# Eight blocks through a two-product adapter: float32 first products that share quarters of W_down, a float32 first up product, other order of sums and scales

**Trace summary.** How to read it: one execution, slowest core, us unless ns; L and a number is a source line. 1 busy time by engine, 2 the same in 40 slices (tenths; PEclk the granted TensorE clock), 3 DMA queues, 4 the chain that set the end, 5 groups by cost and what they waited for, 6 DMA issues and landing times.

```text
span 136.1 us, 1625 instructions; the slowest of 8 cores (131.2 to 136.1 us)
## 1 busy us (share of the span) xinstructions
PE 101.2 (74%) x434; PEld 46.0 (34%) x434; DVE 88.9 (65%) x193; ACT 68.1 (50%) x95; POOL 46.8 (34%) x54
## 2 busy tenths in 40 slices
PE   0000599978988998956999998599999999995000
PEld 0000244423343453422344543344445445441000
DVE  0630694369979571099866699376999599359830
ACT  4003426599969955095499966392225242240000
POOL 4068797830373477100001000311031538210730
PEclk9999999999999999998699999999999999999855
DMA  3026999999999999999600000210003330700303
GB/s 23 9 75 229 303 300 311 345 359 342 315 367 341 347 321 371 309 354 319 240 10 5 2 0 0 111 43 5 0 0 154 154 156 5 303 7 0 154 0 154
DMA packets 5355, 23.29 MB, mean 171 GB/s; under 512 B 857, under 2 KB 857, under 8 KB 4194
## 3 DMA queue, kind: packets, MB, share of 16 engines
q0 software_dynamic: 5040, 23.07, 49.0%
q1 hardware_dynamic: 306, 0.11, 0.9%
HBM read 18.98 MB, written 4.19 MB: 170 GB/s over the span
## 4 chain that ended last, share of the span: by engine, by line
PE 47%; DVE 21%; ACT 7%; DMA 7%; issue 6%; another core or an unknown queue 4%; POOL 2%; DVEq 1%; POOLq 1%; SPq 0%
PE u_ps L954 19%; PE z_ps L942 13%; PE z_ps L925 10%; DVE weights L660 7%; DMA xT<-x,half_row_at 4%; ACT weights L400 4%; DMA const<-consts 2%; DVE hT L711 2%; DVE rows L755 2%; DVE rows L747 2%; PE u_ps L961 2%; ACT weights L404 2%; PE hT_ps L906 1%; ACT x L417 1%
## 5 line engine op out<-in xcount | busy, mean ns | idle before, releaser
L954 PE MATMUL u_ps<-weights,hT 128*128 (+1 forms) x192 | 43.9, 379 | 1.1 <-DVE weights L660 1.1
L942 PE MATMUL z_ps<-weights,x 128*128 (+1 forms) x144 | 34.2, 393 | 2.7 <-DVE x L680 2.7
L925 PE MATMUL z_ps<-stage,xT 128*128 128x512 f32 x32 | 16.6, 670 | 15.2 <-DMA xT<-x,half_row_at 15.2
L954 PEld LDWEIGHTS u_ps<-weights,hT 128*128 128x128 f16 x192 | 18.4, 98 | 22.4 <-issue 1.1
L942 PEld LDWEIGHTS z_ps<-weights,x 128*128 128x128 f16 x144 | 14.3, 100 | 20.0 <-issue 5.8
L316 POOL DMA_INDIRECT out<-rows,row_at x8 | 9.1, 1138 | 31.6 <-DVE rows L755 31.4
L312 POOL TENSOR_TENSOR norm<-norm,minus_half 128x1 f32<-128x1 f32 x8 | 6.4, 804 | 30.1 <-ACT norm L446 29.7
L443 ACT ACTIVATE spread<-rows,moments 128x1024 bf16<-128x1024 f32 x7 | 8.0, 1143 | 15.4 <-DVE moments L723 15.4
L400 ACT ACTIVATE weights<-stage 128x1024 bf16<-128x1024 f32 (+1 forms) x6 | 8.0, 1333 | 12.5 <-DMA stage<-w_down,quarter_at 10.0
L925 PEld LDWEIGHTS z_ps<-stage,xT 128*128 128x128 f32 x32 | 6.6, 216 | 22.5 <-issue 22.1
L755 DVE SCALAR_TENSOR_TENSOR rows<-rows,norm,gamma_beta_at 128x1024 f32<-128x1024 f32 x8 | 10.3, 1284 | 3.1 <-POOL norm L312 2.1
(11 more groups left out here) (102 smaller groups left out, 111.2 us busy)
## 6 DMA issues: line engine op xcount, KB each, us to landing
rows<-x,half_row_at POOLq DMA_INDIRECT x8, 15.0
out<-rows,row_at POOLq DMA_INDIRECT x8, 3.4
xT<-x,half_row_at POOLq DMA_INDIRECT x6, 16.8
rows<-biases SPq DMA_DIRECT2D x1, 54.0 KB
const<-consts SPq DMA_DIRECT2D x1, 47.5 KB, 3.2
stage<-w_down,quarter_at POOLq DMA_INDIRECT x2
weights<-w_up,up_half_at POOLq DMA_INDIRECT x2
weights<-w_down,down_half_at POOLq DMA_INDIRECT x2, 14.4
```

Source lines behind the costliest of these rows:

```text
L925: pe.matmul(z_ps[:, s % 2, :], transposed(s)[:, c * P:(c + 1) * P], staged(0, c * K, K), start=(c == 0), stop=False)
L942: pe.matmul(z_ps[:, s % 2, :], x16[:, s % 2, a, c * P:(c + 1) * P], w_at(rank[s], DOWN, w, c * K, K), start=(c == 0 and a == HI and w == H ...
L954: pe.matmul(u_ps[:, s % 2, n * BANK:(n + 1) * BANK], hT[:, s % HTRING, a, c, :], w_at(rank[s], UP, w, c * H + n * BANK, BANK), start=(c == ...
```

**Old kernel.**

| what | value |
|---|---|
| time, median of 3 runs | 140.84 us (139.27 to 147.13) |
| time of the profiled execution | 137.96 us |
| span of the profiled core (core 3, the slowest) | 136.1 us |
| instructions | 1625 |
| PE / DVE / ACT / POOL busy | 101.2 / 88.9 / 68.1 / 46.8 us |
| chain that ended last | PE 47%, DVE 21%, ACT 7%, DMA 7%, issue 6% |
| mean granted TensorE clock, cores 0 to 7 | 0.958 to 0.973 |

**Computes.**

```python
# x (64, 128, 1024) f32; itok_B_1_2 (64,) picks one of R = 3 roles for each sequence
h = einsum('bsh,bhk->bsk', x, W_down[role]) + b_down[role]      # H = 1024 -> K = 512
h = gelu(h)
u = einsum('bsk,bkh->bsh', h, W_up[role]) + b_up[role]          # K = 512 -> H = 1024
y = x + u
out = (y - mean(y)) * rsqrt(var(y) + 1e-5) * gamma[role] + beta[role]
```

**Change tried.**

- Down 0 and down 1 (float32) take turns: two chunks of H each on the first quarter of W_down, two each on the second, then four each. The loads of x for blocks 0 and 1 both stand ahead of the second quarter.
- Up 0 is float32 as well, from the staged W_up; block 0's h is only copied out of PSUM and neither scaled nor split.
- ScalarE runs gelu(0) ahead of most of the split of W_down. Its square of x of block 0 is gone, and VectorE takes a quarter of W_down and x of block 2.
- The sums over x are grouped (1, 2), (3, 4), (5), (6, 7), where they were (0, 1, 2), (3), (4), (5), (6, 7): nine totals, where there were ten. The totals stand at other places of TensorE's list.
- Down 2 and down 3 go by halves of H: the passes with the hi part of x, then the pass with its lo part, and each half waits only for its pieces of the weights; the rest of the down and up products is as it was. Blocks are counted from 0 here.
- VectorE's list has lo_h(4) ahead of scale_y(0) and finish(0), and prepare_z(4) directly behind prepare_z(3).

The diff, cut to its core:

```diff
...
 PASSES = ((HI, HI), (HI, LO), (LO, HI))
+PASSES_BY_X = ((HI, (HI, LO)), (LO, (HI,)))
 DOWN, UP = 0, 1
...
-X_GROUPS = ((0, 3), (3, 4), (4, 5), (5, 6), (6, 8))
-X_GROUP = [g for g, (first, end) in enumerate(X_GROUPS) for _ in range(first, end)]
-SUMS = ("b0", "w0", "x0", "w1", "w2", "x1", "x2", "w3", "x3", "x4")
+X_GROUPS = ((1, 3), (3, 5), (5, 6), (6, 8))
+X_GROUP = {s: g for g, (first, end) in enumerate(X_GROUPS) for s in range(first, end)}
+SUMS = ("b0", "w0", "x0", "w1", "w2", "x1", "x2", "w3", "x3")
...
             load_half(0, X_T)
+            load_half(1, X_T)
             load_w(0, 1)
...
             load_w(0, 2)
-            load_half(1, X_T)
             load_half(2, X_T)
...
             pool.wait_ge(wlo_ready, FIRST_PIECE[2])
+            pool.wait_ge(u_done, 1)
             load_half(6, X_T)
...
+            def keep_h():
+                act.wait_ge(hT_done, 1)
+                act.activation(float_hT, hT_ps[:, :, :].rearrange("p c t -> p (c t)"), ACT.Copy).then_inc(hhi_ready, 1)
...
             square_w(0, 0, wsquares_ready)
-            square_x(0)
+            square_x(1)
             square_w(0, 1, wsquares_ready)
             square_w(0, 2, wsquares_ready)
-            square_w(0, 3, wsquares_ready)
             act.wait_ge(wscale_ready, 1)
             hi_w(0, 0, whi_ready)
-            square_x(1)
+            gelu(0)
             hi_w(0, 1, whi_ready)
-            square_x(2)
+            hi_x(2)
             hi_w(0, 2, whi_ready)
-            hi_x(2)
             hi_w(0, 3, whi_ready)
-            gelu(0)
+            gelu(1)
+            keep_h()
             square_w(1, 0, wsquares_ready)
             square_w(1, 1, wsquares_ready)
-            hi_h(0)
             square_w(1, 2, wsquares_ready)
-            gelu(1)
+            gelu(2)
+            hi_h(1)
             act.wait_ge(wscale_ready, 2)
...
             hi_w(1, 1, whi_ready)
-            hi_h(1)
             hi_w(1, 2, whi_ready)
+            hi_h(2)
             hi_w(1, 3, whi_ready)
-            gelu(2)
             square_w(2, 0, wsquares_ready)
             square_w(2, 1, wsquares_ready)
-            hi_h(2)
             square_x(3)
+            square_x(4)
             act.wait_ge(wscale_ready, 3)
...
             hi_w(2, 1, whi_ready)
-            square_x(4)
+            hi_x(4)
             square_x(5)
-            hi_x(4)
             square_w(3, 0, wsquares_ready)
...
             def add_w(m):
-                if m == 1:
-                    dve.wait_ge(vector_squares_ready, 1)
-                power_w(m, m + 1, FIRST_PIECE[m + 1] - (1 if m >= 1 else 0), wsquares_ready, wsum_ready, wpow_ready)
+                if m < 2:
+                    dve.wait_ge(vector_squares_ready, m + 1)
+                power_w(m, m + 1, FIRST_PIECE[m + 1] - min(m + 1, 2), wsquares_ready, wsum_ready, wpow_ready)
...
+            def square_x(s):
+                dve.wait_ge(xT_loaded[s], DMA)
+                dve.wait_ge(xsum_ready, s - 1)
+                dve.scalar_tensor_tensor(out=squares[:, :], in0=transposed(s), scalar=1.0, in1=transposed(s),
+                                         op0=ALU.mult, op1=ALU.mult, accum_out=xsum[:, s:s + 1]).then_inc(xsum_ready, 1)
...
             def make_y(s):
-                dve.wait_ge(uundo_ready, s + 1)
+                if s >= 1:
+                    dve.wait_ge(uundo_ready, s)
                 dve.wait_ge(x_loaded[s], DMA)
                 dve.wait_ge(u_done, s + 1)
-                dve.scalar_tensor_tensor(out=row(s), in0=u_ps[:, s % 2, :], scalar=undo[:, s, 1:2], in1=row(s),
+                dve.scalar_tensor_tensor(out=row(s), in0=u_ps[:, s % 2, :], scalar=undo[:, s, 1:2] if s >= 1 else 1.0, in1=row(s),
                                          op0=ALU.mult, op1=ALU.add, accum_out=ysum[:, s:s + 1]).then_inc(y_ready, 1)
...
             read_bound()
+            square_w(0, VECTOR_SQUARED)
             add_w(0)
             scale_w(0)
+            square_x(2)
+            power_x(0)
             split_w(0, 0)
+            scale_x(0)
             split_w(0, 1)
-            power_x(0)
-            scale_x(0)
-            prepare_z(0)
+            lo_x(2)
             split_w(0, 2)
-            lo_x(2)
-            prepare_z(2 - 1)
+            split_w(0, 3)
             prepare_z(2)
-            split_w(0, 3)
+            prepare_z(1)
             square_w(1, VECTOR_SQUARED)
             add_w(1)
-            lo_h(0)
+            lo_h(1)
             scale_w(1)
-            prepare_u(0)
             split_w(1, 0)
             split_w(1, 1)
-            lo_h(1)
             split_w(1, 2)
+            lo_h(2)
             split_w(1, 3)
...
             prepare_u(2)
+            make_y(0)
             add_w(2)
-            make_y(0)
-            lo_h(2)
             scale_w(2)
...
             prepare_z(3)
+            prepare_z(4)
             split_w(2, 0)
             lo_x(3)
+            split_w(2, 1)
+            lo_x(4)
+            make_y(1)
             power_x(2)
-            make_y(1)
-            split_w(2, 1)
             scale_x(2)
-            prepare_z(4)
-            lo_x(4)
+            prepare_z(5)
             make_y(2)
             add_w(3)
-            power_x(3)
             scale_w(3)
-            scale_x(3)
-            prepare_z(5)
             lo_x(5)
...
             split_w(3, 1)
+            lo_h(4)
             scale_y(0)
+            power_x(3)
             finish(0)
-            power_x(4)
-            lo_h(4)
-            scale_x(4)
             lo_h(5)
+            scale_x(3)
             lo_x(6)
...
-            def float_down(s, inserts=()):
-                for c in range(HC):
+            def float_down(s, first, end, inserts=()):
+                for c in range(first, end):
                     for at, insert, what in inserts:
...
                         pe.wait_ge(xT_loaded[s], DMA)
-                    pe.matmul(z_ps[:, s % 2, :], transposed(s)[:, c * P:(c + 1) * P], staged(0, c * K, K),
+                    pe.matmul(z_ps[:, s, :], transposed(s)[:, c * P:(c + 1) * P], staged(0, c * K, K),
                               start=(c == 0), stop=False)
-                add_b_down(s)
+                if end == HC:
+                    add_b_down(s)
+            def float_up(inserts=()):
+                pe.wait_ge(hhi_ready, 1)
+                for c in range(KC):
+                    for at, insert, what in inserts:
+                        if at == c:
+                            insert(what)
+                    pe.wait_ge(w_loaded[1][c], DMA)
+                    for n in range(H // BANK):
+                        pe.matmul(u_ps[:, 0, n * BANK:(n + 1) * BANK], float_hT[:, c * P:(c + 1) * P],
+                                  staged(1, c * H + n * BANK, BANK), start=(c == 0), stop=False)
+                for n in range(H // BANK):
+                    last = pe.matmul(u_ps[:, 0, n * BANK:(n + 1) * BANK], z_rows[:, 0, :],
+                                     bias_rows[:, K + n * BANK:K + (n + 1) * BANK], start=False, stop=True)
+                last.then_inc(u_done, 1)
...
                 pe.wait_ge(h_ready, s - 1)
+                if s in (FLOATS, SECOND):
+                    pe.wait_ge(xhi_ready, s - FLOATS + 1)
+                    for half in range(2):
+                        for a, w in PASSES_BY_X:
+                            if half == 0 and a == LO:
+                                pe.wait_ge(xlo_ready, s - FLOATS + 1)
+                            for c in range(half * HC // 2, (half + 1) * HC // 2):
+                                if a == HI:
+                                    for at, insert, what in inserts:
+                                        if at == c:
+                                            insert(what)
+                                    if s == FLOATS and c % 2 == 0:
+                                        pe.wait_ge(wlo_ready, c // 2 + 1)
+                                    if s == SECOND and c % (HC // 2) == 0:
+                                        pe.wait_ge(wlo_ready, FIRST_PIECE[2] + half + 1)
+                                for part in w:
+                                    pe.matmul(z_ps[:, s % 2, :], x16[:, s % 2, a, c * P:(c + 1) * P],
+                                              w_at(rank[s], DOWN, part, c * K, K),
+                                              start=(c == 0 and a == HI and part == HI), stop=False)
+                    add_b_down(s)
+                    return
                 pe.wait_ge(xlo_ready, s - FLOATS + 1)
...
                             insert(what)
-                    if s == FLOATS and c % 2 == 0:
-                        pe.wait_ge(wlo_ready, c // 2 + 1)
-                    if s == SECOND and c % (HC // 2) == 0:
-                        pe.wait_ge(wlo_ready, FIRST_PIECE[2] + c // (HC // 2) + 1)
                     for a, w in PASSES:
...
                 rank.append(pe.value_load(rank_at[0:1, s:s + 1], min_val=0, max_val=R - 1))
-            float_down(0, [(4, total, "b0")])
```

(57 more changed lines are left out.)

**Effect.** The kernel now needs 3.6% less time.

The changed kernel took 135.41 us (median of 4 runs, lowest 133.83) where the kernel before took 140.06 (median of 4, lowest 138.90): 0.964 of it, interval 0.9577 to 0.9703, 5.0 us less by the ratio. The profiled execution took 133.83 us and its slowest core, now core 7, 132.0 us.

A forecast was written before the change was run, and what follows sets the result against it. TensorE was taken to set the end, by its chain of waits from 86.57 to 121 us. Gains of 1.2 + 1.3 + 1.7 = 4.2 us of 140.8, perhaps 0.5 given back, gave 137.0 us, range 133.0 to 140.3.

The forecast's parts named there:

- start and first up product: Down 0 and 1 by turns gain 1 to 1.5 us; float32 first up product drops waits; 1.2 us net in the sum.
- down 3 by halves: Down 3 starts on the hi part of x and half of the weights, ahead of lo_x (1.28 us): about 1.3 us.
- order of VectorE's list: lo_h(4) ahead of two full-row operations removes TensorE's 1.85 us wait; 1.7 us in the sum.
- 0.5 given back: Whole kernel: perhaps 0.5 us lost again to a lower granted clock or VectorE's fuller queue.
- 1.7 us of dearer matmuls: First up product in float32: 16 records of 0.45 us for 24 of 0.23 us, 7.2 for 5.5.
- The late total of W_down: The w0 total inside the second float stretch makes every split of W_down 1.5 us later; part of the no-change case.
- Regrouped totals: Grouped sums over x hold TensorE, as block 3 waits for block 4's squares; no change, 140.5 us.
- The rival: Grouped sums or late w0 total, with the dearer up product, eat the gain: 140.5 us; within 2% had 0.28.
- The late scale on the slowest cores: Block 3's scale, 5.26 us late with TensorE standing 2.65 us, expected to stay since transfers still fill that time.

**Why the time came out as it did, step by step.**

The forecast was 137.0 us (133.0 to 140.3), faster. It came out 135.41 us. Direction and size held, but the three terms of the sum (start and first up product, down 3 by halves, order of VectorE's list) were 1.2, 1.3 and 1.7 us where the runs showed 2.2, 0.4 to 1.0, and 2.05. On the slowest core some 0.6 us went back through the totals' new places (an estimate: the 0.9 to 1.0 us of the halves less the 0.3 us that blocks 3 to 5 gained there), and its first product started 0.4 us later. That the total came out close is in part luck: the misses cancel. (140.8 less 4.2 with 0.5 given back is 137.1; the forecast rounds it down.)

**The main cause, 2.05 us of the 4.1 us that the slowest core lost (136.1 to 132.0):** VectorE now writes the lo part of h of block 4 ahead of two full row operations of block 0. TensorE waited 1.85 us for that lo part, with nothing else to do, on the chain that sets the end. VectorE on core 3 of the kernel before, then on core 7 of the changed one:

```profile
83.02 1.28 DVE L747 SCALAR_TENSOR_TENSOR rows<-rows,moments,gamma_beta_at 128x1024 f32<-128x1024 f32 x1
84.41 1.28 DVE L755 SCALAR_TENSOR_TENSOR rows<-rows,norm,gamma_beta_at 128x1024 f32<-128x1024 f32 x1
...
85.68 0.74 DVE L711 SCALAR_TENSOR_TENSOR hT<-hT_ps,h_scale,hT 128x512 f16<-128x512 f32 x1
```

```profile
80.82 0.75 DVE L728 SCALAR_TENSOR_TENSOR hT<-hT_ps,h_scale,hT 128x512 f16<-128x512 f32 x1 [0.29 <-ACT hT L443]
81.49 1.27 DVE L765 SCALAR_TENSOR_TENSOR rows<-rows,moments,gamma_beta_at 128x1024 f32<-128x1024 f32 x1
```

From the end of down 5 to the end of up 3 it took 8.55 us before and 6.50 after. With the order put back alone the stretch was 8.65 us and the kernel 0.988 of the one before (0.964 with the change); with the order alone in the kernel before, the stretch was 6.77 us and the kernel 2.0 us faster. The prediction put 1.7 us on it.

**Start and first up product, predicted 1.2 us net.** The prediction had the two float32 down products end 1 to 1.5 us sooner by taking turns on each quarter of W_down, and a float32 first up product that saves a wait and costs 1.7 us of dearer matmuls. Measured: 1.4 us to the end of down 1 (18.60 to 17.20 us, medians of the cores) and 0.8 us from there to the end of up 2 (26.18 to 25.39), 2.2 us. With down 0 whole and then down 1, 1.3 us came back and, by the stretches behind it, all of it reached the end. The first part was sized right, and the three up products together cost 0.4 us more (19.56 us against 19.20 from the end of down 2), near what 1.7 us of dearer matmuls less the waits of 0.91 and 0.21 us make. The term that the sum lacked is down 2, which took 5.83 us where it took 6.97: its waits for block 0's h (0.47 us) and for the total of W_up inside it (0.25 us) are gone, and smaller gaps with them. That depends on the float32 up product. With up 0 in float16 again, the total of W_up back inside down 2 and the lists as before, TensorE stood 3.14 us for that total, down 1 to up 2 took 28.2 to 29.3 us, and the kernel was at 0.995 of the one before. So the turns are lost without the rest; the rest isn't lost without the turns (25.39 us with down 0 whole as well). The late total of W_down, named as a danger, did no harm to down 2.

**Down 3 by halves, predicted 1.3 us: mis-sized.** The prediction had down 3 start ahead of the lo part of x (1.28 us) on the slowest core and end as much earlier. The slowest cores are those with a late scale: VectorE gets the total over x of block 3 microseconds late there (more on it below). In one piece on such cores down 3 starts 1.15 us later (3.50 us of waiting, 2.35 in halves) and ends 0.9 to 1.0 us later, so the step is nearly right there. On the other cores it is worth only 0.4 us: the second half waits 0.58 us for VectorE's split of the second half of W_down, which stands behind the lo part of x in VectorE's list. An early start of a product whose last operand isn't earlier buys little.

**Regrouped totals, named as the way to no change.** They did cost something, 1.15 us on the cores without a late scale: blocks 3 to 5 (from the end of up 2 to the end of down 5) took 18.7 us instead of 17.55, although the halves help. The total of the second W_down now stands behind up 1, and that of x for blocks 3 and 4 at the second chunk of up 2. With both moved ahead, down 3 ended 5.4 us behind up 2 instead of 6.7, but up 2 waited 0.5 us for the second of them, and 0.5 us net came back; the rest goes with the grouping itself or with VectorE's longer list, which no run separates. On the slowest core it seems to have eaten most of what the halves gave: from up 2 to the end of down 3 it was 9.93 us before and 9.60 after. The rival was right in kind, too small to win.

**The late scale on the slowest cores, predicted to stay.** It stayed. On core 3 of the kernel before, the total over x of block 3 ended at 52.44 us and VectorE used it at 57.47; TensorE then stood 2.65 us for VectorE. The prediction counted that wait, but the cost is larger: blocks 3 to 5 took 21.89 us there and 17.55 on undisturbed cores, 4.3 us more. The other part is the clock. Behind the idle 2.65 us TensorE's granted clock fell to 0.50 (1.2 of 2.4 GHz) for some 3 us, and down 3 took 7.3 us from its first matmul where it takes 5.6 at 1.00. From 64 to 66 us TensorE ran 7 matmuls on core 3 and 11 on core 5, which had no late scale (count behind PE busy, clock third from the end):

```profile
64.00:66.00 2.00, 2.00 (x7) 0.70 (x6) 2.00 (x2) 0.00 (x0) 0.00 (x0) 0.50 0.96 350
```

```profile
64.00:66.00 2.00, 2.00 (x11) 0.88 (x9) 2.00 (x2) 2.00 (x3) 0.00 (x0) 1.00 0.96 332
```

The changed kernel pays the same: VectorE's wait is shorter (2.50 us instead of 5.26) because the total stands later in TensorE's list, but VectorE goes on 2.5 us ahead of the end of up 2 where it was 2.3, TensorE stands 2.34 us, and down 3 falls to 0.50 again. Blocks 3 to 5 took 21.60 us on core 7 of the changed kernel, and 22.99 and 23.01 on the same core number in two kernels whose lists are the changed ones up to there (lo part of block 4 put back; down 0 whole), so a lower cost of the late scale isn't shown.

What takes it away is shown in one run: with the transfers that nobody needs yet held back in the kernel before, the late scale vanished on every core and the time was 134.78 us against a median of 139.09 (137.73 to 141.05), 4.3 us less. That is nearly as much as the whole change brings, and it wasn't part of it. Moving the total alone left VectorE's wait at 4.7 to 5.8 us. Full DMA engines aren't enough by themselves, though: with the totals of the second W_down and of x for blocks 3 and 4 moved ahead in the changed kernel, no core had a late scale at 372 GB/s. What else it takes, and whether it is the transfers or GpSimd's issuing of them, stays open.

**What to carry to other kernels.**

Look first at the chain that sets the end for a short operand (0.75 us) that stands behind long ones (1.28 us each) in another engine's fixed list: swapping them gave 2 us here, more than running a product in halves (0.4 to 1.0 us). When a product is made to start earlier, ask when its last operand is ready, and where the totals that make its scale stand. Where only some cores are slow, compare a slow one with an undisturbed one stretch by stretch: the difference is a cause of its own, here one that went when transfers that could wait were held back. And price a long wait of TensorE with the slower matmuls behind it, not by the wait alone: 2.65 us of waiting cost 4.3 here.

**What the runs showed of the hardware.**

- VectorE can go on much later than the record of the TensorE instruction that it waits for ends, while the DMA engines are full. On core 3 of the kernel before the total over x of block 3 stands at 52.26 us, and VectorE's next operation at 57.47:

```profile
52.26 0.18 PE L885 MATMUL sum_ps<-xpow,ones 128*128 128x2 bf16 x1 [0.42 <-DVE wroot L628]
```

- Behind that total TensorE's own records run on without a gap (3.74 of 4 us busy from 52 to 56 us; what is missing lies ahead of it). The Trainium skill says, in Perfetto Trace Analysis, section Tensor Engine Instruction (MATMUL, LD_WEIGHTS), that the end of a TensorE record is computed from the instruction's size, and that the increment is pushed only once PSUM has acknowledged the writes. The trace agrees in so far as the record ends 5.0 us before VectorE's operation starts; which of the two was late, the matmul or its increment, no run shows.
- In the kernel before the same two cores of a chip are slow each time: cores 1 and 3 at 135.6 to 137.9 us in 10 runs on one (once with core 2, at 136.0), cores 5 and 7 at 135.9 to 138.4 in 5 runs on another, most others at 131 to 134. With the total moved, all four cores of one die had it. With all cores loading, core 3 moved 344 GB/s at a DMA share of 1.03 and core 5, which had no late scale, 337 at 1.02, so the rate doesn't tell them apart. The Trainium skill, HBM Reference, section Specifications (TRN2), says that two cores share an HBM domain and get about 358 GB/s each when both stream; the traces agree with the rate, within 6%.
- TensorE's granted clock fell from 1.00 to 0.50 (2.4 to 1.2 GHz) behind an idle time of 2.34 us (core 7 of the changed kernel), 2.35, 2.65 and 3.50 us, and was 1.00 again 2.5 to 4.6 us after TensorE had begun again. Behind idle times of 0.34, 0.58 and 1.50 us ahead of down 3 it stayed at 1.00.
- A float32 matmul of 128x512 is two records of 0.45 us, 0.9 us together, and a float16 one takes 0.22 (5.34 us for 24). The Trainium skill, FP8 and Floating Point Precision, section TensorE Precision Notes, has true float32 as four passes through the array; the rows agree.
